# Norm ahead of the gelus, values in column halves, and more expert half steps in the first attention's loop

**Profile.** The page is one execution under the profiler, slowest core; times in us unless marked ns, Lnnn a source line. Parts: engine busy times, 40 slices in busy tenths (PEclk is TensorE's granted clock), DMA queues, the critical chain, the costliest instruction groups (busy, mean ns, idle before and its releaser), DMA issues.

```text
span 1201.5 us, 17644 instructions
## 1 busy us (share of the span) xinstructions
PE 1043.4 (87%) x6700; PEld 610.0 (51%) x6700; DVE 745.6 (62%) x1556; ACT 541.1 (45%) x1059; POOL 233.0 (19%) x250
## 2 busy tenths in 40 slices
PE   5988888988998898888899889888889888889898
PEld 4445646653443564655343466565434356456433
DVE  6647375387855738448775755736785674763567
ACT  4364454534544355444353447443535334535222
POOL 1314032220003205032000412303100140322200
PEclk9899999999999999999999999999999999999879
DMA  8220000001121000000212000000111200000022
GB/s 240 50 37 1 1 1 1 1 1 56 47 59 30 1 2 1 1 1 3 68 49 44 27 1 1 2 1 0 38 46 55 35 1 1 1 1 1 1 90 62
DMA packets 60868, 31.72 MB, mean 26 GB/s; under 512 B 38189, under 2 KB 51184, under 8 KB 60784
## 3 DMA queue, kind: packets, MB, share of 16 engines
q1 hardware_dynamic: 59684, 30.42, 9.5%
q10 hardware_dynamic: 972, 0.16, 0.1%
q0 software_dynamic: 128, 0.01, 0.0%
HBM read 28.02 MB, written 2.36 MB: 25 GB/s over the span
## 4 chain that ended last, share of the span: by engine, by line
PE 64%; DVE 21%; ACT 11%; issue 4%; DMA 0%; SPq 0%; DVEq 0%; ACTq 0%
PE bank L1194 5%; PE bank L1187 4%; PE bank L1008 4%; PE bank L896 4%; PE bank L1081 4%; PE bank L1200 4%; PE bank L994 3%; PE bank L811 3%; PE bank L968 3%; PE bank L1039 3%; DVE mx L1848 2%; PE bank L1009 2%; PE bank L710 2%; PE bank L660 2%; PE bank L796 2%
## 5 line engine op out<-in xcount | busy, mean ns | idle before, releaser
L593 POOL TENSOR_TENSOR arena<-arena,rot 128x256 f32<-128x256 f32 x64 | 53.2, 832 | 561.3 <-ACT arena L1397 561.3
L1706 DVE TENSOR_REDUCE mx<-bank 128x2 f32<-128x512 f32 x128 | 81.7, 683 | 29.0 <-PE bank L768 28.5
L1349 ACT ACTIVATE PT<-bank 128x512 f32<-128x512 f32 x128 | 69.5, 595 | 65.7 <-PE bank L796 65.6
L896 PE MATMUL bank<-w_qkv,hT 128*128 128x512 f32 x192 | 88.7, 601 | 7.7 <-DVE hT L1734 5.1
L1522 ACT ACTIVATE arena<-bank,vhalf 128x512 f32<-128x512 f32 (+1 forms) x68 | 46.8, 688 | 104.5 <-PE bank L1187 104.5
L710 PE MATMUL bank<-cf 128*128 128x512 f32 x176 | 88.6, 609 | 0.0
L2041 DVE SCALAR_TENSOR_TENSOR arena<-bank,vcol,wb 128x512 f32<-128x512 f32 x64 | 48.0, 749 | 65.4 <-ACT arena L1522 54.3
L1454 ACT ACTIVATE PT<-bank 128x320 f32<-128x320 f32 x128 | 48.8, 433 | 64.9 <-PE bank L994 64.9
L1194 PE MATMUL bank<-nT,w_u 128*128 128x512 f32 x128 | 73.4, 657 | 1.9 <-DVE arena L2055 1.9
L1848 DVE TENSOR_REDUCE mx<-bank 128x2 f32<-128x384 f32 (+1 forms) x96 | 53.2, 597 | 33.7 <-PE bank L968 33.7
L1861 DVE RECIPROCAL rsum<-bank 128x4 f32<-128x4 f32 x64 | 11.5, 180 | 99.3 <-PE bank L1022 98.5
(11 more groups left out here) (238 smaller groups left out, 2194.9 us busy)
## 6 DMA issues: line engine op xcount, KB each, us to landing
wb<-w_dram SPq DMA_DIRECT2D x128, 128.0 KB, 2.9
w_qkv<-in_L_ffn_wqkv SPq DMA_DIRECT2D x2, 768.0 KB
x_tok<-in_x SPq DMA_DIRECT2D x4, 256.0 KB, 3.0
c_tok<-in_ctx SPq DMA_DIRECT2D x4, 256.0 KB, 3.3
order_dram<-att SPq DMA_DIRECT2D x16, 64.0 KB, 4.1
x_tok<-order_dram SPq DMA_DIRECT2D x8, 128.0 KB, 2.1
out<-o_out SPq DMA_DIRECT2D x4, 256.0 KB, 2.3
w<-in_L_ffn_w SPq DMA_DIRECT2D x2, 341.0 KB
```

The costliest lines, as they stand in the source:

```text
L593: nc.gpsimd.tensor_tensor(qk_s[:, m, :, 0:h2], qk[:, m, :, h2:LD], tab[:, :, 0:h2].to_broadcast([128, LH, h2]), ALU.mult)
L896: mm(bank[proj[n % 6]][:, :], hT[:, :, :].rearrange("p b n -> p (b n)")[:, 128 * t:128 * t + 128], w_qkv[:, l, INNER * part:INNER * part + ...
L1349: A(PT[:, n % 4, :, :].rearrange("p a b -> p (a b)"), bank[5 + n % 2][:, :], ACT.Exp, scale=float(DH) ** -0.5).then_inc(s_a_exp, 1)
L1706: V.tensor_reduce(mx[:, t, 8 * e + 2 * pp:8 * e + 2 * pp + 2], bank[3 + e][:, :].rearrange("p (a k) -> p a k", a=2), AX_X, ALU.max).then_i ...
```

**Timings so far.**

| what | value |
|---|---|
| time, median of 3 runs | 1203.59 us (1202.55 to 1213.24) |
| the profiled execution, its span | 1203.48 us, 1201.5 us |
| busy: PE, DVE, ACT, POOL | 1043.4, 745.6, 541.1, 233.0 us |
| mean granted TensorE clock | 0.979 |
| share of the chain of waits: PE, DVE, ACT, issue | 64%, 21%, 11%, 4% |
| one layer of turn 2: scores of the first pair to the next layer's | 691.16 to 765.68 us |
| two pairs of experts behind the loop, from up to up | 646.23 to 652.20 us |
| one pair inside the loop: up, down, gate | 1.05 + 0.86 + 1.06 us |

**Task.**

```python
qkv = shift_token(x) @ wqkv                    # 8 heads of 64
q, k = rotary(l2norm(q) * qs, l2norm(k) * ks)  # window 64, looks one window back
attn = softmax(mask(8.0 * q @ k.T))
x = x + (attn @ v) @ wo
h = layernorm(shift_token(x)) * lg + lb
a, g = split(h @ w1 + b1)
x = x + (a * gelu(g)) @ w2 + b2
```

```python
down = (silu(x @ Wg + bg) * (x @ Wu + bu)) @ Wd + bd
```

**Change tried.** In the feed-forward part ScalarE does the second batch's norm ahead of all six gelus, and the first batch's contraction moves behind the second batch's hidden matmuls. The values of the two heads of a pair go to the two halves of PSUM's partitions (column halves of TensorE). The sums of the exponentials of four heads are matmuls with ones, 32 columns wide, into four quarters. The exponentials have eight buffers for four, and the quotients are taken for two pairs at once. The first attention's loop runs up to the (9 + s + s // 4)-th half step at its step s, for 9 + s.

```diff
+        def reached(s):
+            return 9 + s + s // 4
-        lv = sb("lv", [128, T, LH, LD + 1])
+        lv = sb("lv", [128, T, LH, LD])
+        def probs(n):
+            n = n % 8
+            return PT[:, n, :, :].rearrange("p a b -> p (a b)")[:, 0:320] if n < 4 else part(320 * (n - 4), 320)
 # PE, DVE and ACT: first attention's loop
-                        experts(9 + s)
+                        experts(reached(s))
 # PE: value_B(g)
-                            for e in range(2):
-                                o, h = bank[g % 2][0:LD + 1, N * e:N * e + N], 2 * p + e
-                                P = PT[:, (2 * g + e) % 4, :, :].rearrange("p a b -> p (a b)")
-
-                                mm(o[:, 0:192], lv[:, TPB * bb, h, :], P[:, 0:192], start=True, stop=True)
-                                last = mm(o[:, 128:256], lv[:, TPB * bb + 1, h, :], P[:, 192:320],
-                                          start=False, stop=True, skip_group_check=True)
+                            o = bank[g % 2]
+                            for kt in range(2):
+                                w, q0 = 192 - 64 * kt, 128 * kt
+                                for e in range(2):
+                                    last = mm(o[64 * e:64 * e + 64, q0:q0 + w], lv[:, TPB * bb + kt, 2 * p + e, :],
+                                              probs(2 * g + e)[:, 192 * kt:192 * kt + w], start=kt == 0, stop=True,
+                                              skip_group_check=True)
+                            if g % 2:
+                                for kt in range(2):
+                                    w, q0 = 192 - 64 * kt, 256 + 128 * kt
+                                    for n in range(4):
+                                        last = mm(o[32 * n:32 * n + 32, q0:q0 + w], ones[:, 0:32],
+                                                  probs(2 * g - 2 + n)[:, 192 * kt:192 * kt + w], start=kt == 0, stop=True,
+                                                  skip_group_check=True)
 # PE: back_B(g)
-                            for t in range(TPB):
-                                for e in range(2):
-                                    k = 2 * t + e
-                                    last = tr(bank[2 + g % 2][:, (LD + 1) * k:(LD + 1) * k + LD + 1],
-                                              oraw[0:LD + 1, g % 2, N * e + 128 * t:N * e + 128 * t + 128],
-                                              ident[0:LD + 1, 0:LD + 1])
+                            for at in range(0, 512 if g % 2 else 256, 128):
+                                last = tr(bank[2 + g % 2][:, at:at + 128], oraw[:, g % 2, at:at + 128], ident)
 # PE: feed-forward part
-                        contracted(0)
                         pe.wait_ge(s_normal, of(s_normal, NB * (2 + l) + 2))
                         for c in range(len(HCH)):
                             hidden(1, c)
+                        contracted(0)
 # ACT: raw_B(g) and the exponentials
-                            A(oraw[0:LD + 1, g % 2, :], bank[g % 2][0:LD + 1, :], ACT.Copy).then_inc(s_l_values_out, 1)
+                            w = 512 if g % 2 else 256
+                            A(oraw[:, g % 2, 0:w], bank[g % 2][:, 0:w], ACT.Copy).then_inc(s_l_values_out, 1)
-                                if n >= 4:
-                                    act.wait_ge(s_l_values, of(s_l_values, base // 2 + (n - 4) // 2 + 1))
+                                if n >= 8:
+                                    act.wait_ge(s_l_values, of(s_l_values, base // 2 + 2 * (n // 4) - 2))
 # ACT: feed-forward part
-                        gelu(0, 0)
                         turned_out(2)
                         turned_out(3)
-                        gelu(0, 1)
-                        gelu(0, 2)
                         squared(2 + l, 1, 1)
-                        log_exp()
                         norm_act(2 + l, 1, 1)
+                        for c in range(len(HCH)):
+                            gelu(0, c)
                         for c in range(len(HCH)):
                             gelu(1, c)
 # DVE: one quotients_B(g) for two quotient_B
+                        def quotients_B(g):
+                            dve.wait_ge(s_l_values_turned, of(s_l_values_turned, k + 2))
+                            sums = bank[3][:, 256:512].rearrange("p (t n x) -> p t n x", t=TPB, n=4)
+                            r = rsum[:, TPB * bb:TPB * bb + TPB, 2 * p:2 * p + 4]
+                            V.reciprocal(r.unsqueeze(3), sums[:, :, :, 0:1]).then_inc(s_l_reciprocal, 1)
+                            for e in range(2):
+                                V.tensor_tensor(..., ALU.mult).then_inc(s_l_normalised, 1)
                         rotated(6)
-                        quotient_B(0)
                         rotated(7)
                         scaled(4, l)
                         scaled(5, l)
-                        quotient_B(1)
+                        quotients_B(0)
                         scaled(6, l)
                         scaled(7, l)
-                        quotient_B(2)
-                        quotient_B(3)
+                        quotients_B(2)
                         maxima(1)
 ...
                         output_added(0)
-                        quotient_B(4)
-                        quotient_B(5)
-                        quotient_B(6)
+                        quotients_B(4)
                         normal_B(0)
-                        quotient_B(7)
+                        quotients_B(6)
-                        times_gelu(0, 0)
                         output_added(1)
-                        times_gelu(0, 1)
-                        times_gelu(0, 2)
                         normal_B(1)
+                        for c in range(len(HCH)):
+                            times_gelu(0, c)
                         layer_added(l, 0)
```

More of the change, by code:

```diff
@@ L371, in flamingo @@
         s_l_values_turned = sem("s_l_values_turned", 16)
-        s_l_reciprocal = sem("s_l_reciprocal", 16)
+        s_l_reciprocal = sem("s_l_reciprocal", 8)
         s_l_normalised = sem("s_l_normalised", 16)
@@ L1351, in attention @@
                         if n % 2:
-                            experts(9 + n // 2)
+                            experts(reached(n // 2))
                         if n in (9, 17, 25):
@@ L1364, in attention @@
                             A(kf_exp[:, :], kf_min[:, :], ACT.Exp).then_inc(s_c_k_exp, 1)
-                    experts(9 + PAIRS_A)
+                    experts(reached(PAIRS_A))
                     act.wait_ge(s_a_values, of(s_a_values, PAIRS_A))
@@ L1392, in projected @@
                                 if part == 2:
-                                    A(lv[:, t, :, 0:LD], src[:, :].rearrange("p (h d) -> p h d", h=LH), ACT.Copy)\
+                                    A(lv[:, t, :, :], src[:, :].rearrange("p (h d) -> p h d", h=LH), ACT.Copy)\
                                         .then_inc(s_l_projection_out, 1)
@@ L1451, in local @@
                                 act.wait_ge(s_l_scores_less_max, of(s_l_scores_less_max, base + n + 1))
-                                if n >= 4:
-                                    act.wait_ge(s_l_values, of(s_l_values, base // 2 + (n - 4) // 2 + 1))
-                                A(PT[:, n % 4, :, :].rearrange("p a b -> p (a b)")[:, 0:320], bank[5 + n % 3][:, 0:320],
+                                if n >= 8:
+                                    act.wait_ge(s_l_values, of(s_l_values, base // 2 + 2 * (n // 4) - 2))
+                                A(probs(n), bank[5 + n % 3][:, 0:320],
                                   ACT.Exp, scale=8.0).then_inc(s_l_exp, 1)
@@ L1571, in _ @@
             V.memset(mx_p[:, :, :, :, :], 0.0)
-            V.memset(hT[:, :, :], 0.0)
-            V.memset(lv[:, :, :, LD:LD + 1], 1.0).then_inc(s_setup, 1)
+            V.memset(hT[:, :, :], 0.0).then_inc(s_setup, 1)
             dve.wait_ge(s_setup_turned, 1)
@@ L1853, in maxima @@
                             max_split(T + NB * l + bb, slice(TPB * bb, TPB * bb + TPB))
-                        def quotient_B(g):
+                        def quotients_B(g):
                             k = l * NB * LH // 2 + g
                             bb, p = g // (LH // 2), g % (LH // 2)
[L1858 to L1864, removed]
+                            dve.wait_ge(s_l_values_turned, of(s_l_values_turned, k + 2))
+                            sums = bank[3][:, 256:512].rearrange("p (t n x) -> p t n x", t=TPB, n=4)
+                            r = rsum[:, TPB * bb:TPB * bb + TPB, 2 * p:2 * p + 4]
+                            V.reciprocal(r.unsqueeze(3), sums[:, :, :, 0:1]).then_inc(s_l_reciprocal, 1)
+                            dve.wait_ge(s_l_reciprocal, of(s_l_reciprocal, k // 2 + 1))
+                            for e in range(2):
+                                src = bank[2 + e][:, 0:256].rearrange("p (t h d) -> p t h d", t=TPB, h=2)
```

(3 more changed lines are left out.)

**Predicted.** It took TensorE to bound the kernel where the change acts, through the second attention's score, value and turn-back matmuls. Terms of -13, +2, +8 and -1 us, stated as -6, gave 1197 us, range 1186 to 1211.

**Effect.** Slower: a run takes 1.1% more time than it did.

The changed kernel took 1223.1 us (median of 4 runs, 1209.96 to 1227.15) against 1204.59 us: a ratio of 1.0114, 95% interval 1.0063 to 1.0166. Ten more runs of the same kernel later gave 1215.09 us against 1208.31 us, a ratio of 1.0058 (1.0024 to 1.0091). It is slower, by 0.6% to 1.1%. A ratio with an interval compares all runs of both kernels and is not the quotient of the two medians, which is 1.0154 for the first measurement and 1.0056 for the second.

A forecast was written before the change was run, and what follows sets the result against it.

The forecast's parts named there:

- The four terms: Second attention -13 us, waits on coupled quotients +2, feed-forward part +8, half steps -1; the stated sum was -6 us.
- The feed-forward term: Feed-forward part: contraction moved behind the hidden matmuls, net of the norm's gain, loses 1.6 and 0.4 us by layer, +8 us.
- The norm ahead of the gelus: Feed-forward part: one table load of 1.28 us leaves the chain, of which about 0.9 us is gained.
- The attention term: Second attention: values, sums and turn back together save 0.4 us for two pairs, 32 of these, -13 us.
- waits on the coupled quotients: Second attention: waits on VectorE's quotients for two pairs at once take 2 us off the 13 us gain.
- the turn back of two pairs: Second attention: six times 128 columns for eight times 65, so 0.50 us grows by about 0.2.
- The overlap that it counted on: Second attention's values: column halves overlap as row halves do, 0.63 us less a pair, 1.26 for two.
- The loop's half steps: First attention's loop: half steps cost as much per pair inside the loop as behind it, -1 us.
- The strongest way to the other side: Shorter attention only waits for VectorE's rotations and the contraction's loss stays: 1211 us.

**Why the prediction was wrong.**

The forecast was 1197 us, 0.6% faster, within 1186 to 1211. The first measurement was 1223.1 us, 1.1% slower by the comparison of all runs, and a second one with ten runs 1215.1 us. Three steps failed: the price of the contraction's move in the feed-forward part, the gain in the attention, and the clock, which was put at nothing.

**The main cause** is the place of the first batch's contraction. Before, its 1.31 us lay in TensorE's wait for the second batch's norm. The change puts it behind the second batch's hidden matmuls. There it is on the chain, and the next layer's projection waits behind it for add and shift. With TensorE's contraction moved alone in the kernel before, the time went to 1235.2 us (ratio 1.0241). At mean clocks of 0.968 to 0.970 that kernel's spans are 1228.9 and 1231.5 us, and those of the kernel before 1211.7 and 1213.5 us: 15 to 20 us apart, beside the 4 x (2.79 + 1.34) = 16.5 us that its feed-forward stages grew by in four turns. With the whole feed-forward order put back into the change, the time was 1202.4 us (ratio 0.9958).

**The sum.** The four terms as forecast, -13 + 2 for the attention and its waits, +8 for the feed-forward part and -1 for the loop, add up to -4 us and not to the stated -6 us. They give 1199.6 us. The slip is small beside the miss.

**The feed-forward term.** The prediction saw the loss, but at 1.6 us for a first layer and 0.4 us for a second, 8 us in four turns. This step failed by its size. Measured from a layer's first hidden matmul to the next stage's first matmul, at equal clock, the stages grew by 40.58 - 37.96 = 2.62 us and 26.05 - 24.86 = 1.19 us. With the old order put back they were 38.34 and 25.23 us, so the order's own part is 2.24 and 0.82 us, 12.2 us in four turns; with the order alone changed in the kernel before it was 12.4 us. Two terms make it up:

- The contraction's move alone costs 40.75 - 37.96 = 2.79 us in a first layer (1.31 for itself, 1.18 for add and shift, 0.27 for a projection of 2.84 us where 2.57 stood) and 1.34 us in a second.
- The norm ahead of the gelus gives back 0.52 us a layer, not 0.9. The wait is shorter by less than the 1.28 us of the table load that went, as the variance matmul of 0.71 us came out from under it. The Trainium skill, "ScalarE: Activation LUTs", section "What ACT_TABLE_LOAD costs", has about 1283 ns for the load, and the trace agrees with its 1.28 us. By the same section of the Trainium skill a switch costs 2.66 us with its drain; the load here stood on the chain with 1.28 us, and 0.52 us were gained by its going.

**The attention term.** Forecast: -13 us, and +2 for waits on the coupled quotients, -11 us. The stage from the first scores to the first hidden matmul shrank by 36.55 - 35.52 = 1.03 us a layer, -8.2 us. But the stage behind it kept 0.38 and 0.37 us that the old order did not take away, +3.0 us: TensorE idles for 0.22 us a layer until the coupled quotients let it turn the heads, where it did not wait before, and the first hidden matmul, which had waited 0.26 us for its norm, now starts at once, so that the stage begins earlier. Together the attention gained 5.2 us. This step failed too, by its size, in the turn back above all. A pair's values went from 1.23 to 0.69 us (0.60 forecast), the sums took 0.68 (0.65 forecast), and the turn back of two pairs 0.96 us instead of 0.50 (0.7 forecast): on the chain that is 2 x 0.54 - 0.68 - 0.46 = -0.06 us for two pairs, no gain at all, where 2 x 0.63 - 0.65 - 0.2 = 0.4 us was forecast. What was gained came mostly from waits of the value matmuls for the exponentials, 5.5 us before in 8 waits, or 0.69 us a layer, which are gone. That the eight buffers did this was not tried alone. The prediction had no term for these waits. The overlap that it counted on did come, but the turn back used it up, so what gain there was came in part by luck.

**The loop's half steps.** Forecast: -1 us. From the first scores to the last turn-back a turn's first attention grew from 64.98 to 70.12 us, and from there to the second attention's scores it shrank from 51.32 to 45.34 us, at equal clocks: -0.84 us in each of three turns, -2.5 us.

At one clock the terms give 12.2 - 5.2 - 2.5 = +4.5 us where the forecast's give -4. Between runs at mean clocks of 0.979 to 0.980, 1208.2 against 1201.6 us, 6.6 us were measured; 2 us are left unassigned.

**The clock.** The prediction left it out, although the three runs of the kernel before already lay between 1202.55 and 1213.24 us. With TensorE busy for only 0.70 of 2.50 us in the norm's wait, the clock fell to 1.2 GHz behind it in 6 and 4 of 8 feed-forward parts in two profiles, at 1.68 us each. With one more dummy matmul in the wait, the contraction back in it, or two dummies for it, it fell in none of 24. The Trainium skill, "TensorE: Matmul & The Clock Gate", in its part on the clock gate, says that the throttled state is the default and activity releases it. By that rule, the trace agrees: what went was filler that was real work. Yet for the whole kernel these falls are not resolved: the change with one more dummy matmul had a ratio of 1.0056, and without it 1.0058. In the first pair of profiles, 23.8 us apart, the terms at one clock made 4.5, six falls behind the norm's wait 10.1, two falls in the second attention 3.0, turn 0's first attention 54.8 - 45.2 = 9.6, and the last experts -4.0 (84.0 us before, 80.0 after, at a higher clock): 23.2 us. So most of that difference stands beside falls of the clock, and for the falls other than the six no run settles the cause. Turn 0's first attention, which the change does not touch, was as short as in the kernel before in the second profile of the change (45.2 us), but longer, 51.1 to 55.1 us from its first scores to its last turn-back against 45.5, in every other profile with the contraction moved. Whether that is chance or comes from the order stays open.

The strongest way to the other side, as it was given, had the contraction's loss stay and the shorter attention only wait for VectorE's rotations, which ends at 1211 us. The loss stayed, but the second half did not come: the attention gained, though half of what was forecast. It had no term for the clock either.

**What to carry to other kernels.**

Work that fills a wait is free only where it stands. Before moving it, find the next gap that would take it, and count what now queues behind it (here 1.3 us of matmuls brought 1.2 us of add and shift with them). On TensorE such a filler may also hold up the clock: if it is moved, put a dummy matmul in its place and look whether the hidden stretch behind it keeps its length. And time a kernel over enough runs to see its clock's spread, and compare runs at the same mean granted clock, before a per cent is read as the program's. Remember that this also takes out what a change does to the clock.

**What the runs showed of the hardware.**

- Two matmuls into column halves ran at 1.8 times the rate of one behind the other: 0.69 us for 1.23 us, for 320 columns of two heads in float32. Four into quarters took 0.68 us for 320 columns.
- The clock fell behind a stretch in which TensorE never stood idle for longer than 1.38 us at a time, but was busy for only 0.70 of 2.50 us; it did so 10 times in 16, and behind a stretch just as thin (0.84 of 2.70 us) it once did not.
- The changed kernel had mean granted clocks between 0.964 and 0.980 over its fourteen runs, and spans between 1207.9 and 1225.3 us. The kernel before had 0.968 to 0.984, and 1200.5 to 1213.5 us.
- A table load of 1.28 us that left the chain of waits shortened it by 0.52 us, since a matmul of 0.71 us had run under it.
